# Three-pass fp32r projections in the last layer, with splitting, residual and channel sums moved to other engines

## The edit

- Last layer, k, v and r: weights are split once into high and low fp32r parts (ScalarE, VectorE), stored to DRAM and reloaded for each item into four slots, since the core's memory doesn't hold all of them. The input is split too: ScalarE makes `xp_hi`, GpSimd makes `xp_lo` over `xp` once the four mixes have been read. Each fill of 3 f32 matmuls becomes 9 fp32r matmuls.
- Last layer, residual: the input is copied in DRAM to the output, and GpSimd's queue adds the two branches with accumulating transfers, each waited for before its next step; ScalarE does the scaling by gamma_s and gamma_g.
- State-space layer: the statistics of the input and output are sums accumulated by ScalarE; ScalarE also makes the whole first half of the residual, and some VectorE work is put in another order.
- The semaphores of the state-space layer are cleared and freed for the layers behind it.

The core of the diff (declarations, unchanged neighbours and the renamed waits are left out):

```diff
+            def input_sums(i):
+                act.wait_ge(x_loaded, 16 * (i + 1))
+                for n in range(2 * CT):
+                    t, kind = n // 2, n % 2
+                    if n >= 2:
+                        act.wait_ge(x_summed.sem, x_summed.now() - 1)
+                    nc.scalar.activation(first_sums[:, 1 + kind, :], xin[:, t * T:(t + 1) * T], (ACT.Identity, ACT.Square)[kind],
+                                         accum_out=x_sums[:, kind, t:t + 1]).then_inc(x_summed.next(), 1)
+
+            def output_sums(i, half):
+                act.wait_ge(out_made.sem, out_made.at(CT * (half + 1), i))
+                for kind in range(2):
+                    if x_summed.count:
+                        act.wait_ge(x_summed.sem, x_summed.now())
+                    if out_summed.count:
+                        act.wait_ge(out_summed.sem, out_summed.now())
+                    nc.scalar.activation(first_sums[:, :, cols(half)], residuals[i % 2][:, :, cols(half)], (ACT.Identity, ACT.Square)[kind],
+                                         accum_out=out_sums[:, kind, half:half + 1]).then_inc(out_summed.next(), 1)
...
-                for n in range(first, end + 1):
-                    if n < end:
-                        m, half = n % CT, n // CT
-                        if n == 0:
-                            dve.wait_ge(res_added, 16 * CT * (i + 1))
-                        dve.wait_ge(decoded.sem, decoded.at(n + 1, i))
-                        nc.vector.tensor_tensor(xres[:, m, cols(half)], xres[:, m, cols(half)], bank("dec", i, n), ALU.add).then_inc(out_made.next(), 1)
-                    if first == 0 and n < CT and batch(i + 3):
-                        measure(i + 3, n)
-                    if n > first:
-                        last = n - 1
-                        dve.wait_ge(out_made.sem, out_made.at(n, i))
-                        nc.vector.bn_stats(out_stats[:, last, :], xres[:, last % CT, cols(last // CT)]).then_inc(step.next(), 1)
-                if end < 2 * CT:
-                    return
-                out = moments_out[:, i, :]
-                dve.wait_ge(step.sem, step.now())
-                dve.sem_inc(gn.turn, 1)
-                nc.vector.bn_aggr(out, out_stats[:, :, :].rearrange("p a b -> p (a b)")).then_inc(step.next(), 1)
-                dve.wait_ge(step.sem, step.now())
-                nc.vector.scalar_tensor_tensor(out[:, 1:2], out[:, 0:1], out[:, 0:1], out[:, 1:2], ALU.mult, ALU.add).then_inc(out_measured.next(), 1)
+                for n in range(first, end):
+                    m, half = n % CT, n // CT
+                    if n == 0:
+                        dve.wait_ge(res_added, 16 * CT * (i + 1))
+                    dve.wait_ge(decoded.sem, decoded.at(n + 1, i))
+                    nc.vector.tensor_tensor(xres[:, m, cols(half)], xres[:, m, cols(half)], bank("dec", i, n), ALU.add).then_inc(out_made.next(), 1)
...
+                def scale_second():
+                    if here:
+                        scale(norm2, y, inv_made2, scaled2, i)
+                    if batch(i - 1):
+                        outputs(i - 1, EARLY, 2 * CT - 1)
+                    if here:
+                        lows(i, 0)
+
                 if i == -2:
...
+        linear_at = [last.store_at + 4 * CT * C * n for n in range(4)]
+        slots = [nc.alloc_sbuf_tensor_at(f"lin_slot{n}", [P, CT, C], F32R, offset=linear_at[n]) for n in range(4)]
+        parts_kv = nc.alloc_sbuf_tensor_at("lin_parts_kv", [P, 4, CT, C], F32R, offset=mixes_at)
+        parts_r = nc.alloc_sbuf_tensor_at("lin_parts_r", [P, 2, CT, C], F32R, offset=k_at)
+        parts = {("Wk", n): parts_kv[:, n, :, :] for n in range(2)} | {("Wv", n): parts_kv[:, 2 + n, :, :] for n in range(2)} | \
+            {("Wr", n): parts_r[:, n, :, :] for n in range(2)}
+        parts_dram = {key: nc.dram_tensor(f"{key[0]}_part{key[1]}", [P, CT, C], F32).ap() for key in parts}
+        wo_dram = nc.dram_tensor("Wo_turned", [P, CT, C], F32).ap()
         side = sb("side3", [P, T])
...
+            sp.dma_start(wo_dram, last.lin_w["Wo"]).then_inc(parts_stored, 16)
+            for n, name in enumerate(("Wk", "Wv", "Wr")):
+                sp.wait_ge(part_low.sem, part_low.at(n + 1))
+                for part in range(2):
+                    sp.dma_start(parts_dram[name, part], as_f32(parts[name, part])).then_inc(parts_stored, 16)
+            sp.wait_ge(parts_stored, 16 * 7)
+
+            def load_k():
+                for part in range(2):
+                    sp.dma_start(as_f32(slots[part][:, :, :]), parts_dram["Wk", part]).then_inc(k_parts_loaded, 16)
+
+            def load_v_low():
+                sp.dma_start(as_f32(slots[3][:, :, :]), parts_dram["Wv", 1]).then_inc(v_low_loaded, 16)
+
+            load_k()
+            sp.dma_start(as_f32(slots[2][:, :, :]), parts_dram["Wv", 0]).then_inc(v_high_loaded, 16)
+            load_v_low()
             with sp.Fori(0, B) as i:
+                sp.dma_start(x_out[bass.ds(i, 1)].rearrange("a (p t) n -> p (a t n)", t=CT),
+                             x_in[bass.ds(i, 1)].rearrange("a (p t) n -> p (a t n)", t=CT)).then_inc(res_copied, 16)
                 sp.wait_ge(xin_free.sem, i + 1)
                 sp.dma_start(xin[:, :], x_in[bass.ds((i + 1) % B, 1)].rearrange("a (p t) n -> p (a t n)", t=CT)).then_inc(x_loaded, 16)
-                sp.wait_ge(stored, i * 16 + 16)
-                sp.dma_start(xres[:, :, :].rearrange("p t n -> p (t n)"), x_in[bass.ds(i, 1)].rearrange("a (p t) n -> p (a t n)", t=CT)).then_inc(res_loaded, 16)
-                sp.wait_ge(out_made.sem, out_made.at(2 * CT, i))
-                sp.dma_start(x_out[bass.ds(i, 1)].rearrange("a (p t) n -> p (a t n)", t=CT), xres[:, :, :].rearrange("p t n -> p (t n)")).then_inc(stored, 16)
-            sp.wait_ge(stored, 16 * B + 16)
+                sp.wait_ge(product.sem, product.at(filled_at("kv", 4 * CT - 1), i))
+                for part in range(2):
+                    sp.dma_start(as_f32(slots[part][:, :, :]), parts_dram["Wr", part]).then_inc(r_parts_loaded, 16)
+                sp.dma_start(last.lin_w["Wo"], wo_dram).then_inc(wo_loaded, 16)
+                sp.wait_ge(product.sem, product.at(filled_at("gate", 2 * CT - 1), i))
+                load_k()
+                sp.wait_ge(mixed.sem, mixed.at(2 * CT, i))
+                load_v_low()
             sp.wait_ge(x_loaded, 16 * B + 16)
...
+            def keep_low(nth):
+                pool.wait_ge(xp_high.sem, xp_high.at(1) + nth)
+                pool.wait_ge(mixes_made.sem, mixes_made.at(4) + 4 * nth)
+                for t in range(CT):
+                    ins = pool.tensor_tensor(xp_lo[:, t, 1:S + 1, 1:S + 1], xp[:, t, 1:S + 1, 1:S + 1],
+                                             as_f32(xp_hi[:, t, :]).rearrange("p (a b) -> p a b", b=S), ALU.subtract)
+                ins.then_inc(xp_low.sem, 1)
+
+            keep_low(0)
+            for i in range(B):
+                pool.wait_ge(res_copied, 16 * (i + 1))
+                for m in range(CT):
+                    target = x_out[i:i + 1].rearrange("a (p t) n -> t p (a n)", t=CT)[m]
+                    pool.wait_ge(side_scaled.sem, side_scaled.at(m + 1, i))
+                    pool.dma_start(target, side[:, :], accum_op=ALU.add).then_inc(side_stored, 16)
+                    pool.wait_ge(side_stored, 16 * (CT * i + m + 1))
+                    pool.sem_inc(side_free.sem, 1)
+                keep_low(i + 1)
+                for m in range(CT):
+                    target = x_out[i:i + 1].rearrange("a (p t) n -> t p (a n)", t=CT)[m]
+                    pool.wait_ge(out_made.sem, out_made.at(2 * m + 2, i))
+                    pool.dma_start(target, v[:, m, :], accum_op=ALU.add).then_inc(out_stored, 16)
+                    pool.wait_ge(out_stored, 16 * (CT * i + m + 1))
+                    pool.sem_inc(out_free.sem, 1)
 
         @block.scalar
...
+            def keep_high(i):
+                for t in range(CT):
+                    ins = nc.scalar.activation(xp_hi[:, t, :], xin[:, t * T:(t + 1) * T], ACT.Identity, scale=gn.rstd[:, :], bias=gn.shift[:, :])
+                ins.then_inc(xp_high.next(), 1)
+                act.wait_ge(xp_high.sem, xp_high.at(1, i))
                 act.sem_inc(xin_free.sem, 1)
 
             nc.scalar.preload_act_table_set("natural_log_exp_and_others")
+            for name in ("Wk", "Wv", "Wr"):
+                nc.scalar.copy(parts[name, 0], last.lin_w[name]).then_inc(part_high.next(), 1)
             group_rstd(None)
             normalise(None)
+            keep_high(None)
...
+                def scale_side(m):
+                    act.wait_ge(side_bent.sem, side_bent.at(m + 1, i))
+                    nc.scalar.activation(side[:, :], side[:, :], ACT.Copy, scale=cols["gamma_s"][:, m:m + 1]).then_inc(side_scaled.next(), 1)
...
+                scale_side(2)
+                for n in range(2 * CT):
+                    m, half = n // 2, n % 2
```

(113 more changed lines are left out.)

91 lines of the change are left out of this document (58 added, 33 removed).

## What the kernel has to compute

```python
def s5(x):                                   # layer 1, u is (8, 1024, 384)
    fx = layernorm(u, ln1_g, ln1_b)
    xs = associative_scan(lam_bar, B_bar @ fx)          # over the 1024 positions
    y = gelu(2 * real(Cc @ xs) + D * fx) + fx
    fy = layernorm(y, ln2_g, ln2_b)
    z1, z2 = split(fy @ W_enc.T)
    return (z1 * gelu(z2)) @ W_dec.T + fy

def rwkv(x):                                 # layer 3
    k, v, r = x_seq @ Wk.T, x_seq @ Wv.T, sigmoid(x_seq @ Wr.T)
    h = r * (wkv_scan(w, u, k, v) + flip(wkv_scan(w, u, flip(k), flip(v)))) * 0.5
    out_g = layernorm(h, ln_g, ln_b) @ Wo.T
    y = leaky_relu(batchnorm(conv3x3(x, conv_w)), 0.01)
    return out_g * gamma_g + y * gamma_s
```

## Baseline

| what | value |
|---|---|
| profiled execution | 4192.26 us, span 4190.5 us |
| state-space layer, stretch 1900 to 2550 us | PE busy 591.95, DVE 573.74, ACT 274.04, POOL 92.33 us; clock 0.96 |
| first item of the last layer, stretch 2870 to 3030 us | PE busy 131.40, DVE 139.36 us; clock 0.90 |
| last layer, stretch 3355 to 3515 us | PE busy 158.34, DVE 132.93, ACT 80.05, POOL 0.00 us; clock 1.00 |
| last layer, start | SyncE issues the first input load at 2880.10 us |
| transfer `xin<-x`, 1536 KB | 6.9 us from issue to landing (median) |
| VectorE mix `mixes<-xp` | 1.86 us each |
| VectorE `side` at its last bend in an item | starts 3368.95 us, 1.22 us |

### Profiler output for the unedited kernel

One profiled execution on the slowest core, in us unless ns is written; L12 is line 12 of the kernel. 1 busy time (PEld: TensorE's weight loads), 2 busy tenths in 40 slices (PEclk: granted clock), 3 DMA queues, 4 the chain that ended last, 5 costly groups with the idle time before them and its releaser, 6 DMA issues. The chain is left out here.

```text
span 4190.5 us, 54246 instructions
## 1 busy us (share of the span) xinstructions
PE 3797.6 (91%) x17274; PEld 2344.5 (56%) x17274; DVE 3078.0 (73%) x3175; ACT 2299.9 (55%) x3657; POOL 1395.3 (33%) x1140
## 2 busy tenths in 40 slices
PE   6999999999999999936999996565999999999999
PEld 5777778686868787613554553443444444444443
DVE  4768676767677675468999985256877877878888
ACT  2867677777768686734344422214554544544644
POOL 1857676766767575721112101231000000000000
PEclk8999999999999999967999998778999999999999
DMA  4333333343434242221212123684011011011010
GB/s 130 83 102 106 107 100 113 95 118 93 118 87 119 86 127 71 57 91 32 59 51 66 52 55 105 175 232 140 0 45 45 0 45 45 0 45 45 0 45 15
DMA packets 119468, 324.72 MB, mean 77 GB/s; under 512 B 46578, under 2 KB 48194, under 8 KB 110546
## 3 DMA queue, kind: packets, MB, share of 16 engines
q1 hardware_dynamic: 107282, 276.76, 21.7%
q0 software_dynamic: 10960, 37.38, 4.0%
q10 hardware_dynamic: 1008, 7.67, 0.6%
HBM read 203.12 MB, written 101.30 MB: 73 GB/s over the span
## 5 line engine op out<-in xcount | busy, mean ns | idle before, releaser
L439 POOL TENSOR_TENSOR probs_lo<-probs,probs_hi 128x512 fp32r<-128x512 f32 x848 | 1164.1, 1388 | 588.3 <-ACT probs L486 568.2
L552 DVE TENSOR_REDUCE maxima<-m_psum 128x1 fp32r<-128x1024 f32 x512 | 625.1, 1222 | 370.5 <-PE m_psum L730 369.7
L485 ACT ACTIVATE probs_hi<-s_psum 128x512 fp32r<-128x512 f32 x1024 | 614.0, 600 | 327.0 <-PE o_psum L759 220.0
L2539 PE MATMUL psum<-mixes,last_weights 128*128 128x512 f32 x1728 | 751.1, 592 | 0.0
L486 ACT ACTIVATE probs<-s_psum 128x512 f32<-128x512 f32 x1024 | 608.1, 594 | 0.0
L2539 PEld LDWEIGHTS psum<-mixes,last_weights 128*128 128x128 f32 x1728 | 327.5, 190 | 409.8 <-issue 409.8
L743 PE MATMUL s_psum<-q_all,k_hi 128*128 128x512 f32 x1024 | 430.5, 420 | 26.4 <-ACT probs L486 26.1
L759 PE MATMUL o_psum<-probs_lo,v 128*112 128x512 f32 x1024 | 412.1, 402 | 12.8 <-DVE probs_lo L634 7.9
L754 PE MATMUL o_psum<-probs_hi,v 128*112 128x512 f32 x1024 | 404.6, 395 | 0.0
L744 PE MATMUL s_psum<-q_all,k_lo 128*128 128x512 f32 x1024 | 404.5, 395 | 0.0
L2546 PE MATMUL psum<-xp,last_weights 128*128 128x512 f32 x864 | 383.0, 597 | 18.3 <-DVEq L2423 13.3
(11 more groups left out here) (336 smaller groups left out, 6190.3 us busy)
## 6 DMA issues: line engine op xcount, KB each, us to landing
xin<-x SPq DMA_DIRECT2D x17, 1536.0 KB, 6.9
xin<-in_x SPq DMA_DIRECT2D x16, 1536.0 KB, 7.3
k_hi<-k_rows_hi SPq DMA_DIRECT2D x128, 192.0 KB, 3.4
k_rows_hi<-stage_hi SPq DMA_DIRECT2D x48, 256.0 KB, 2.1
k_rows_lo<-stage_lo SPq DMA_DIRECT2D x48, 256.0 KB, 2.3
q_rows_hi<-stage_hi SPq DMA_DIRECT2D x48, 256.0 KB, 2.2
q_rows_lo<-stage_lo SPq DMA_DIRECT2D x48, 256.0 KB, 2.5
k_lo<-k_rows_lo SPq DMA_DIRECT2D x64, 192.0 KB, 4.2
```

The source lines that it names most:

```text
L439: pool.tensor_tensor(probs_lo[:, u % RING, :], probs[:, u % RING, :], as_f32(probs_hi[:, u % RING, :]), ALU.subtract).then_inc(pool_low.ne ...
L485: nc.scalar.activation(probs_hi[:, u % RING, :], s_psum[:, u % 2, :], ACT.Exp, scale=SCALE)
L552: nc.vector.tensor_reduce(maxima[:, g % 2, tile:tile + 1], source, AX.X, ALU.max, negate=True).then_inc(rows_max.next(), 1)
L2539: ins = nc.tensor.matmul(bank, conv_w[:, t, down, factor, m * P:(m + 1) * P], mixes[:, factor, t, down:down + S, :].rearrange("p a b -> p ...
```

## Expected

TensorE was taken to bound the last layer, with VectorE's chain close behind. Items -32, start and end +34, state-space layer -20: 4192 - 32 + 34 - 20 = 4174, called 4175 us, range 4128 to 4218.

## Timing with the edit

Change in run time: +0.61%.

The changed kernel takes 4216.83 us (median of 4 runs, 4213.82 to 4221.5) against 4192.06 us before: a ratio of 1.0061, 95% interval 1.0046 to 1.0076. It is slower by about 25 us; 4175 us was predicted, with 4128 to 4218 us as the range and faster as the likeliest outcome.

A forecast was written before the change was run, and what follows sets the result against it.

The forecast's parts named there:

- The price of a fill: Last layer, TensorE's k/v or gate fills: nine fp32r matmuls 0.23 us apart cost 2.07 instead of 2.6 us.
- The gain per item, 4 us: Last layer: of 9.3 us TensorE saving per item, 4 us remain after stalls, 32 us in all.
- two stalls: Last layer, per item: about 4 us for ScalarE until `side` is free, 1 to 3 us at the item's end.
- The waits that were to shrink: Last layer, VectorE: about 7 us per item waiting for ScalarE's last reciprocal, 4 us from late gate fills, would shrink.
- ScalarE's wait until `side`: Last layer, second convolution bank: ScalarE must wait about 4 us until an accumulating transfer has freed `side`.
- The stall at an item's start: Last layer: GpSimd's low part ends about 3382, against next fills starting at 3381.3, a stall of 1 to 3 us.
- The start of the last layer: Before the first fill: split, 4.1 MB of stores, four mixes and the low part come first, 27 us later, paid once.
- The end: Last item: three transfers in a row behind a low part nobody needs add about 7 us.
- The state-space layer: VectorE loses about 9 us of statistics per item, but TensorE is busy 592 us; gain 2 to 3 us an item, 20 in all.
- TensorE's wait for VectorE's `u`: State-space layer: TensorE waits 25.5 us for VectorE's u, given as a reason the gain stays small.
- The strongest case against the forecast: Last layer: transfers delay GpSimd's low part by 5 us or more per item, gain vanishes, 4212 us; slower overall had 0.31.

## Looking back

### Why the prediction was wrong

The main cause of the slowdown is that the three fp32r products in place of each f32 one save TensorE time which the item doesn't get back, because TensorE and VectorE now wait for buffers that are freed late, while about 42 us of new work at the two ends of the last layer are paid in full. The cuts of the two profiled executions show it: 19.0 us are won ahead of the last layer, 26.0 us lost until its first fill, 16.1 us behind its last products, and the eight items in between take 1.8 us more, where the prediction had them 32 us shorter. From the second item on TensorE is busy 38 us less than before (1072 against 1110) and idle 44 us more.

- **The price of a fill** was right: 2.07 us forecast, 2.12 us measured, against 2.6 us before. Eighteen fills an item then save about 9 us of TensorE's time (the forecast said 9.3, where its own prices give 9.5).
- **The gain per item, 4 us, is the step that failed.** The prediction took 9.3 us of TensorE's saving, set two stalls against it (4 us for a busy buffer of the side branch, 1 to 3 us at the item's start), and let the rest through. In the trace an item goes from 160.35 to 161.3 us. Two couplings hold it, and neither was in the sum.
  - First, the transfers. The accumulating transfer of the first third of v is issued within 1 us of the 1.5 MB copy of the residual in DRAM and the 1.5 MB input load. It keeps GpSimd 13.66 us instead of about 6, ScalarE waits up to 8.6 us to write v, and VectorE's first denominator scan waits 7.3 us on average instead of 3.5.
  - Second, the ring of banks. With the faster fills TensorE reaches the gate fills before VectorE has read the convolution banks that they need. It idles up to 5.6 us in the middle of the item (1.7 us before), and its clock falls to the 1.2 GHz level. VectorE's wait for the layer norm's last inverses grows from 0.2 to 2.4 us; that this comes from the late gate fills is argued from their order, not shown by a run of its own. How much of this coupling is the wait and how much the low clock behind it stays open.
  - What they cost: with the copy and the load held back alone the kernel took 4201.1 us, 16 us less than the change; with VectorE's two bank reads moved ahead of a scan alone it took 4188.6 us, no different from the 4187.8 us of before; with both it took 4154.1 us, and an item 153.5 us. So with those two out of the way an item is 6.9 us shorter than before, and the pieces add up: 4189 - 20 (state-space layer) + 42 (the two ends) - 8 x 6.9 = 4156 us.
  - The kernel before with its reads moved was not measured. As TensorE waits only 1.7 us per item there, at most that much of the 6.9 us can be the moved reads' own.
- **The waits that were to shrink** did: VectorE's for the last reciprocals fell by 4.3 us per item (7.3 to 3.1), as forecast. But its wait ahead of the first denominator scan grew by 3.8 us and the one for the last inverses by 2.2 us, and neither was foreseen.
- **A wait is not a cost.** The prediction charged 4 us per item for ScalarE's wait until `side`, the buffer of the side branch, is free. The wait is there, 6.1 us, but with copy and load held back and the transfer behind this wait left out, the item took 158.3 us against 158.4 with it, and the time fell by 14 us (4187.1 against 4201.1), under 2 us per item. Its cost lies between nothing and 2 us.
- **The stall at an item's start** was right: 1 to 3 us forecast, 1.8 to 2.2 us measured. The low part is cheaper than thought (2.2 us a tile, not 2.6).
- **The start of the last layer** came out in size (27 us forecast, 26.0 measured) by luck. The terms that the forecast lists, 19 us of stores, 7.4 us of mixes and 8 us of low part, make 34 us and not 27, and the largest is not on the path: all stores had landed and the reload was issued at 2878.70, 11.8 us before VectorE's first mix, which waits for them. What was paid instead: VectorE's statistics of the input begin 17.2 us behind the first load instead of 7.4, since VectorE stands idle 5.9 us of these until ScalarE's first high part and then makes the low parts in 3.8 us; the two passes over the convolution weights (7.5 us) stand ahead of the statistics in both kernels. From the normalising to the first fill 19.9 us pass instead of 3.6, for the rest of the convolution weights (5.9), the mixes (7.2) and the low part (6.5); the high part of the input is made beside them.
- **The end** was mis-sized: 7 us forecast, 16.1 measured. Three transfers of 6 us each, one behind the other, follow a low part that nothing reads; without that low part the kernel took 4209.8 us, 7 us less, and in its trace the end is 4.9 us shorter.
- **The state-space layer** was right in size: 20 us forecast; with that part of the change alone the kernel took 4169.5 us against 4190.1, ratio 0.9953. The forecast named TensorE's wait for VectorE's `u` as what is left there, and it stayed (26.7 us in 650 us, 25.5 before); what went is TensorE's wait of 10.8 us for VectorE's additions of the residual.
- **The strongest case against the forecast** named nearly the measured time, 4212 us, and rightly had the gain per item vanish, but for another reason: it had GpSimd's low part come 5 us late. TensorE waited for the low part 2.2 us at most; what came late was the release of v and of two banks. It also had 34 us for the two ends, which took 42, and 15 us for the state-space layer, which gave 19 to 20.

### What to carry to other kernels

When one engine is made faster, look for who frees its buffers and where in that engine's order of work this stands: here moving two short reads ahead of a scan was worth 28 us (4216.8 to 4188.6), and 47 us once the transfers no longer collided, with no work removed. A transfer whose landing frees a buffer on the path should not be issued together with large ones that are not needed for another 40 us or more, although they come from another queue (alone, holding those back was worth 16 us; with the reads moved, 34 us). Count what is paid once at its full chain of waits, and look whether the last pass does work for a successor that isn't there.

### What the runs showed of the hardware

- An accumulating transfer of 512 KB to DRAM takes about 5.5 us from issue to landing (median); beside a 1.5 MB copy within DRAM and a 1.5 MB load it took up to 14.1 us, with only the copy held back up to 11.2 us.
- With gaps of about 2 us in TensorE's work the clock was low behind some and not behind others: behind gaps of 2.24 and 2.30 us (bank reads moved, nothing held back) six matmuls took 2.92 us, behind one of 2.53 us 1.65 us.
- The time of an item differed with the place at which the low clock fell, for the same instructions: 157 us in three items, 160.3 us in the two where the matmuls behind the second gap of the gate fills took 2.93 us (copy and load held back). Whether it is the cause of the difference was not tested.
- GpSimd made a low part of 128x1024 in 2.2 us with VectorE idle beside it, less than twice the 1.28 us that its cheapest 128x512 group took in the state-space layer of before.
